# Layer 0's prologue: two VectorE operations given to GpSimd, the members' mask and a degree sum at other places

**Profiler page.** How to read it: one execution, slowest core, us unless ns; L and a number is a source line. 1 busy time by engine, 2 the same in 40 slices (tenths; PEclk the granted TensorE clock), 3 DMA queues, 4 the chain that set the end, 5 groups by cost and what they waited for, 6 DMA issues and landing times.

```text
span 413.4 us, 8046 instructions; the slowest of 8 cores (410.7 to 413.4 us)
## 1 busy us (share of the span) xinstructions
PE 379.7 (92%) x3152; PEld 199.3 (48%) x3152; DVE 312.2 (76%) x572; ACT 303.9 (74%) x477; POOL 163.1 (39%) x140
## 2 busy tenths in 40 slices
PE   6877999999997889999999999999999899888884
PEld 6764333433345344444445444544443455756753
DVE  4599899999956898687778777878723856886793
ACT  4799799998835497686777786868652947985992
POOL 3204799999930464353444444444410001000003
PEclk9978999999999999999999999999999999999999
DMA  5980000000000000000000000000000000000001
GB/s 115 318 129 8 1 2 0 0 2 0 1 2 1 0 2 2 2 2 0 2 2 2 2 1 2 2 2 2 0 2 0 2 2 2 0 2 2 2 1 27
DMA packets 9493, 6.61 MB, mean 16 GB/s; under 512 B 7280, under 2 KB 8432, under 8 KB 9456
## 3 DMA queue, kind: packets, MB, share of 16 engines
q1 hardware_dynamic: 9456, 6.10, 6.2%
HBM read 5.84 MB, written 0.26 MB: 15 GB/s over the span
## 4 chain that ended last, share of the span: by engine, by line
PE 46%; DVE 12%; ACT 7%; issue 3%; DVEq 0%; POOL 0%; ACTq 0%
PE bank L717 12%; PE bank L875 11%; PE bank L690 8%; DVE l_prob L662 5%; PE bank L729 4%; ACT l_prob L1744 3%; PE bank L905 2%; PE bank L1564 2%; ACT l_prob L1738 2%; DVE l_pt L709 2%; ACT l_prob L669 1%; PE bank L892 1%; PE bank L866 1%; PE bank L1504 1%; PE bank L1549 1%
## 5 line engine op out<-in xcount | busy, mean ns | idle before, releaser
L680 POOL TENSOR_SCALAR l_prob<-l_prob,l_rowinv 128x1024 f32<-128x1024 f32 x64 | 71.6, 1119 | 90.1 <-DVE l_rowinv L676 88.3
L669 ACT ACTIVATE l_prob<-l_prob,l_negmax 128x1024 f32<-128x1024 f32 x72 | 82.5, 1146 | 32.0 <-DVE l_negmax L662 32.0
L662 DVE CUSTOM_DVE_ANT_0 l_prob<-bank,mask 128x1024 f32<-128x1024 f32 x72 | 87.5, 1217 | 12.9 <-PE bank L875 11.6
L163 POOL TENSOR_TENSOR l_r<-l_r,l_ex 128x1024 f32<-128x1024 f32 x32 | 75.7, 2394 | 26.1 <-ACT l_ex L542 26.0
L690 PEld LDWEIGHTS bank<-ident,l_prob 64*128 64x128 f32 x1152 | 44.6, 138 | 53.0 <-issue 35.0
L709 DVE COPY l_pt<-bank 128x512 f32<-128x512 f32 x72 | 49.4, 687 | 26.3 <-PE bank L690 26.3
L875 PE MATMUL bank<-y,xt 64*128 64x512 f32 x256 | 63.4, 606 | 0.9 <-DVE l_negmax L662 0.6
L702 ACT ACTIVATE l_pt<-bank 128x512 f32<-128x512 f32 x72 | 42.5, 591 | 18.2 <-PE bank L690 17.4
L690 PE MATMUL bank<-ident,l_prob 64*128 64x64 f32 x1152 | 49.9, 225 | 3.9 <-DVE l_pt L709 3.5
L717 PE MATMUL bank<-l_pt,twin 128*64 128x512 f32 x224 | 52.6, 600 | 0.0
L536 ACT ACTIVATE l_r<-l_zc,l_nagg 128x1024 f32<-128x1024 f32 x32 | 36.6, 1145 | 7.3 <-DVE l_zc L378 7.2
(11 more groups left out here) (299 smaller groups left out, 554.7 us busy)
## 6 DMA issues: line engine op xcount, KB each, us to landing
pairs<-in_adj_dram SPq DMA_DIRECT2D x4, 1024.0 KB, 10.0
l_ww<-in_L_gnn_Wh_dram SPq DMA_DIRECT2D x2, 256.0 KB, 15.4
x<-in_x_dram SPq DMA_DIRECT2D x1, 256.0 KB, 3.2
l_r<-in_L_gnn_H_dram SPq DMA_DIRECT2D x1, 256.0 KB, 4.2
l_wo<-in_L_gnn_W_out_dram SPq DMA_DIRECT2D x1, 256.0 KB, 14.0
out_dram<-x SPq DMA_DIRECT2D x1, 192.0 KB, 2.4
l_w_in<-in_L_gnn_W_dram SPq DMA_DIRECT2D x2, 32.0 KB, 2.7
l_fcw<-in_L_gnn_fcW_dram SPq DMA_DIRECT2D x2, 32.0 KB, 6.3
```

Source lines behind the costliest of these rows:

```text
L163: nc.gpsimd.tensor_tensor(r[s % 4][:], r[s % 4][:], ex[s % 2][:], ALU.add).then_inc(S["t_done"], 1)
L662: self.nc.vector.tensor_tensor_reduce(out=self.prob[i % 4][:], in0=score, in1=mask, scale=-1.0, scalar=3.0e38, op0=ALU.add, op1=ALU.min, a ...
L669: self.nc.scalar.activation(self.prob[i % 4][:], self.prob[i % 4][:], ACT.Exp, bias=self.negmax[:, c], scale=-1.0, accum_out=self.rowsum[: ...
L680: self.nc.gpsimd.tensor_scalar(self.prob[i % 4][:], self.prob[i % 4][:], self.rowinv[:, i % 4:i % 4 + 1], 1.0, ALU.mult, ALU.mult).then_in ...
```

**Timings so far.**

| what | before |
|---|---|
| time, median of three | 415.09 us |
| profiled execution, its own time | 415.18 us |
| span of its slowest core | 413.4 us |
| PE / DVE / ACT / POOL busy | 92% / 76% / 74% / 39% |
| add on GpSimd, 128x1024, in each of 32 steps | 2394 ns |
| relu and exp on ScalarE in each step | 1145 and 1044 ns |
| one degree sum on ScalarE | 1.05 us and 0.19 us for its accumulator |
| granted TensorE clock, 26 to 32 us | 0.50 of full speed |
| the same, 60 to 120 us | 1.00 |

**Reference program.**

```python
h = jnp.maximum(_layernorm(x, axis=-1), 0.0)

def _L0_gnn_ref(x, H, adj, nhid, W, W_ind, a_node, a_gn, a_ge, fcW, fcb, av):   # x is h of above
    h = x @ W
    s = jax.nn.leaky_relu(h @ a_node, 0.2)
    logits = jnp.where(H.T[None, :, :] > 0, s[:, None, :], NEG)
    alpha = jax.nn.softmax(logits, axis=-1)
    agg = jnp.einsum('ben,bnf->bef', alpha, h)
    beta = jax.nn.sigmoid((h @ a_gn)[:, None, :] + (agg @ a_ge)[:, :, None])
    all_he = beta[..., None] * h[:, None, :, :] + (1.0 - beta[..., None]) * agg[:, :, None, :]
    deg = jnp.maximum(adj.sum(-1), 1.0)[:, None]
    industry = jnp.einsum('nm,bmf->bnf', adj / deg, x @ W_ind)
    all_he, he = jax.nn.elu(all_he), jax.nn.elu(agg)
    def attn_scores(f):
        return jnp.tanh(f @ fcW + fcb) @ av
    logits2 = jnp.where(H[None, :, :] > 0, attn_scores(he)[:, None, :], NEG)
    coefs1 = jax.nn.softmax(logits2, axis=-1)
    g = jnp.einsum('bne,benf->bnf', coefs1, all_he)
    pair = jnp.stack([industry, g], axis=2)
    coefs2 = jax.nn.softmax(attn_scores(pair), axis=-1)
    return jnp.einsum('bnk,bnkf->bnf', coefs2, pair)
```

**Modification.** Beta's low half (two operations of 64x512) and the scaling of `share` (128x1024) go from VectorE's list to GpSimd's. The members' mask goes from the middle of the norm behind its products, and TensorE's turns of that mask from ahead of the turned rows to the place behind them, where four dummy products stood. One degree sum is put ahead of the exponential of the member scores; the two behind `h_t` remain two, with the next index; the loop has five instead of six.

```diff
@@ gpsimd
+            pool.wait_ge(S["spread"], 3)
+            for q, c in enumerate(halves):
+                pool.wait_ge(S["bhi"], q + 1)
+                nc.gpsimd.tensor_tensor(bhl[F:P, c], beta[F:P, c], bhl[F:P, c].bitcast(F32), ALU.subtract)\
+                    .then_inc(S["blo"], 1)
+            pool.wait_ge(S["beta"], 2)
+            pool.wait_ge(S["blo"], 2)
+            nc.gpsimd.tensor_scalar(share[:], share[:], sign[:, 0:1], 0.5, ALU.mult, ALU.add)\
+                .then_inc(S["shared"], 1)
+            pool.wait_ge(S["shared"], 1)
@@ tensor
-            after("hmask")
-            for k in range(NT):
-                last = nc.tensor.transpose(ps_d[0:E, k * P:(k + 1) * P], mask_rows[:, k, :], ident[:])
-            last.then_inc(S["hm_turned"], 1)
...
-            after("w_copied")
-            keep_busy(ps_b[:, 0:P], 4)
+            after("hmask")
+            for k in range(NT):
+                last = nc.tensor.transpose(ps_d[0:E, k * P:(k + 1) * P], mask_rows[:, k, :], ident[:])
+            last.then_inc(S["hm_turned"], 1)
@@ vector
-            norm.on_vector(dve, x, hx, pair, mask_members)
+            norm.on_vector(dve, x, hx, pair)
+            mask_members()
...
-            for q, c in enumerate(halves):
-                after("bhi", q + 1)
-                tt(bhl[F:P, c], beta[F:P, c], bhl[F:P, c].bitcast(F32), ALU.subtract).then_inc(S["blo"], 1)
...
-            after("beta", 2)
-            ts(share[:], share[:], sign[:, 0:1], 0.5, ALU.mult, ALU.add).then_inc(S["shared"], 1)
@@ scalar
+            degree(0)
             after("peak")
...
-            for k in range(2):
+            for k in (1, 2):
                 degree(k)
...
-                if s % 3 == 2 and 5 <= s <= 20:
-                    degree(s // 3 + 1)
+                if s % 3 == 2 and 5 <= s <= 17:
+                    degree(s // 3 + 2)
```

**Effect.** Run time stayed within half a per cent, up by 0.34%.

The kernel with the change takes 416.15 us (median of 12 runs, 415.32 to 419.21) against 415.23 us before. By the medians that is 0.9 us slower; the ratio, 1.0034 with a 95% interval of 1.0019 to 1.0049, makes it 1.4 us. The kernel is slower by 0.34%, where 413.1 us, 0.5% faster, was forecast.

The account below looks back on a forecast made before the run. The prediction took layer 0's prologue to be bound by a serial chain from layer norm to the softmax over members, then ScalarE's copies; 1.55 + 0.3 + 0.1, about 2 us, gave 413.1 us, range 411.2 to 415.2.

Parts of the forecast that it names:

- earlier exponential of the member scores: Layer 0's prologue: the exponential, at 16.01 us before, was forecast to gain 1.55 us, not 2.3, after the first degree sum.
- the early sum: Degree sum ahead of the exponential: waits for adj rows issued at 5.72 us, starts about 13.2, ends at 14.45.
- adverse case: Half-speed TensorE clock for longer, or the degree sum waiting longer for adj: some 2 us lost, 416.5 us; slower, chance 0.08.
- The reciprocal behind the root, not behind H: Layer 0's norm: with the members' mask behind, the reciprocal can start at about 6.6 us, 1.8 us earlier.
- the chain: Layer 0's prologue: v's stationary part copied at 8.24 us instead of 10.29, what follows moving by about 2.1 to 2.3 us.
- GpSimd's part: Beta's low half (1.29 us) and the share (0.75) leave VectorE; worth 0 to 0.3 us, as ScalarE's copy came last.
- The estimate of 1.2 us for each half: Beta's low half on GpSimd: some 1.2 us per half, estimated from 2.39 for twice the width, ending at about the same moment.
- The loop: Loop over pairs: one degree sum fewer (1.24 us), ScalarE and GpSimd nearly level, gives back 0.3 to 0.6 us.
- TensorE's clock: Half speed from 26 to 33 us before; might fall for longer with four dummy products gone, some 2 us lost.

**Why the prediction was wrong.**

**The main cause.** The change moved the degree sums' indices on by one, so that the second sum behind `h_t` reads adj's second load (1 MB), which on most cores lands after ScalarE gets there. On 5 of 8 cores of the profiled execution ScalarE stood in front of it for 1.65 to 4.49 us, with the exponential for `he`, the tanh of beta and every copy of adj behind it in its list. With that sum made to read rows of the first load, and all else as in the change, the kernel took 414.26 us, 0.22% below the kernel before, where the change as made is 0.34% above it. The wait thus costs 1.9 us by the medians (416.15 less 414.26) and 2.3 by the ratios (1.0034 less 0.9978), and the intervals of the two, 1.0019 to 1.0049 and 0.9963 to 0.9994, are apart. With that sum left to the loop the kernel took 413.98 us.

**The step that failed.** The forecast summed 1.55 us for an earlier exponential of the member scores, 0.3 for the loop and 0.1 for GpSimd, and had no term for the load that the later sum reads. It knew the landings of adj only as 7.5, 10.0 and 15.3 us after issue on one core, and used them for the early sum alone. The trace of the kernel before held the answer on its other cores. The second load alone, issued at about 9.1 us, first on core 3, the one that was read, then on core 1:

```profile
DMA to landing us min/median/max: 8.8/8.8/8.8
...
DMA to landing us min/median/max: 12.6/12.6/12.6
```

On core 3 it was there at 17.9 us, about when ScalarE comes to the sum in the new order; on core 1 at 21.7, and on four more cores after 20 us. The forecast's adverse case, 416.5 us, by a longer wait of "the degree sum" for adj or by a slower TensorE clock, comes close to the measured time, but its reasoning had only the early sum's load in view: right resource, wrong sum, and a chance of 0.08. That the two numbers are near is partly luck. Even without the wait the forecast would have missed: 414.26 us is 0.8 us below the kernel before, not 2. The other steps show why.

**A wait is not its full length in time.** On the slowest core ScalarE waited 4.49 us, but adj's third load landed there at 28.25 us, and TensorE has to turn its rows ahead of the first product with beta. In the run whose sum reads the first load, one core had that load at 26.97 us and the product 1.1 us later. By that the product could have come at about 29.4 us on the slowest core, an estimate, where it came at 30.48: on this core the wait of ScalarE alone is worth some 1.1 us, and the late third load would have taken the rest.

**The reciprocal behind the root, not behind H: right in kind.** The forecast had the reciprocal start at 6.6 us instead of behind the mask, and it does: 6.6 on the average of the cores, from 8.15. The exponential of the member scores, forecast for 14.45, ran at 14.46 on average, the early sum having waited for adj's first rows on 6 of 8 cores. But the forecast counted its gain from 16.01 us, a late core; the average before was 15.74, so it gained 1.3 us and not 1.55. That the hour came out to 0.01 us is luck. With only the members' mask and its turns moved, the kernel took 413.51 us against 415.26, a gain of 1.75 us (1.45 by the ratio, 0.9965). That is less than the 2.1 to 2.3 forecast for the chain: the exponential of the member scores came 1.9 us earlier and the first add of the loop 1.5. In that kernel TensorE in its turn waited 0.6 to 2.3 us for a load of adj on five cores (1.19 us at 24.30 us on core 0). On these the limit has moved from the list of operations to the loads.

**GpSimd's part, forecast as 0 to 0.3 us of gain: a loss of some 0.7 us.** The estimate of 1.2 us for each half was near for the first (1.27 us); the second took 1.72. What it left out is that VectorE suffers. Its subtraction for the coefficients, with both inputs in SBUF, took 1.43 us beside GpSimd's low half on most cores and 0.69 without; its last product for them 1.85 us beside the share's scaling and 1.22 without; the reductions kept their 0.69. The subtraction stands in front of ScalarE's exponential, which then idles 0.56 us, and that in front of the copies of adj, the last of which releases the first product with beta. So the relief of VectorE made VectorE late. With beta's low half and the share's scaling back on VectorE the kernel took 415.46 us in place of 416.15, and with both on GpSimd beside the mask's part, the degree sums at their old places, 414.45 where the mask's part alone took 413.51; in both pairs the intervals overlap, and it is the traces that fix the size: 0.7 us more from the exponential for `he` to the first add (13.2 to 13.4 us against 12.6 to 12.8), and the same with the low half alone on GpSimd. The Trainium skill ("SBUF — State Buffer", section "Who interferes with whom") says that a VectorE instruction with two SBUF inputs contends with a GpSimd instruction that reads SBUF, that their shared pair of ports is an exclusive lock, and that issue order decides which of them is blocked. The trace agrees but for 0.1 us: with the low half on GpSimd the subtraction began 0.88 us ahead of the end of GpSimd's first half and lasted 0.75 us longer (1.44 for 0.69), and GpSimd's second half, behind it, took 0.45 more (1.72 for 1.27). On the slowest core of the change the two lay over each other for 0.64 us, and the subtraction lasted 0.50 longer.

**The loop, forecast to give back 0.3 to 0.6 us by one sum fewer: nothing.** From the first add to the end of the last, the median core takes 81.9 to 82.1 us in the three kernels with five sums and 81.9 to 82.2 in those with six.

**TensorE's clock.** It was named as a way to lose. On the slowest core TensorE did nothing from 19.7 to 24.3 us, while ScalarE waited, and its granted clock was 0.50 of full speed from 22 to 34 us, where the slowest core before had 0.50 from 26 to 32. What this adds is small: from the exponential for `he` to the first add that core took 13.6 us, the other seven 13.2 to 13.4. With the mask alone, also without the four dummy products, every core has a stretch at half speed (mean clock 0.985 to 0.990), where two cores before had none (0.997). In the kernel before, these two, and two more with 3.4 us at half speed, took 12.3 us from the exponential for `he` to the first add; the four with 6.9 us at half speed took 12.6 to 12.8. So such a stretch costs about 0.3 us, an estimate. Whether the missing products or the shifted order brings it on wasn't tried.

**What to carry to other kernels.**

An operation that waits for a load holds up everything behind it in its engine's list: before moving one forward, or giving it another index, ask which load it reads and when that lands on the latest core, not on the core shown, since the time is that of the slowest core. Work given to GpSimd that reads SBUF can delay what it is meant to relieve: here VectorE's operation with two inputs in SBUF went from 0.69 to 1.43 us beside it, and the reductions, with one, stayed at 0.69. Put it where VectorE has one input there, or is not on the path.

**What was not expected of the hardware.**

The landing of the same four loads, issued at the same places, differs from core to core and from run to run: the median of the four was 8.7 to 14.7 us on the cores of the kernel before, 9.2 to 15.8 after, 9.2 to 13.3 with the sum left to the loop. In the kernel after, the five cores on which ScalarE waited for the second load moved only 63 to 156 GB/s from 12 to 15 us, the three others 280 to 313; what holds the transfers up there is shown by no run. On core 3 before, the transfers ran at 352 to 360 GB/s from 15 to 20 us. The Trainium skill ("HBM Reference", section "Specifications (TRN2)") gives about 358 GB/s to each core when both cores of a pair stream. Core 3 comes to that, but it is not what each core had: the seven others ran at 115 to 365 GB/s in the same five microseconds, counted one by one.

Two cores in each of the profiled executions before and after take 1.8 us longer in the loop (83.6 to 83.8 us against 81.5 to 82.2), and have a second stretch at half clock within 38 to 46 us. Core 2 of the kernel after has such a stretch too, with 0.50 from 40 to 42 us, and a loop of 82.1. What decides it is open.
